# Third layer's expert lists inverted by one-hot products; rows gathered and scattered expert by expert; context keys made beside the routing

## The edit

- The masks' semaphore is now `tables`. The context's moments come first on VectorE, ahead of the rank (`dve_context3_moments`), its scaling right after the masks (`dve_context3_scaled`), its bias and gain after the counts have been copied from PSUM (`dve_context3_features`). TensorE makes the context's keys and values during the routing, and ScalarE copies them out (`act_context3`) instead of VectorE. SyncE loads the context earlier.
- Slots are inverted. Each choice's slot is split into high = slot / 128 (0 to 39) and low = slot % 128; choices past 640 get a slot that matches no column. VectorE writes a one-hot of low (128 x 32 x 128 elements, bf16), one of high times the choice's segment number plus one, and one of high times the partition number (128 x 32 x 40 each, bf16). 32 accumulating TensorE products of 128 x 128 weights and 80 columns give, for each slot, its segment and lane. `dve_rows` makes `from_row2` (which token row a slot reads) and `to_row2` (where its result goes), each a table of 128 x 40.
- SyncE copies `XN` plainly to `slots2` (2 MB), in token order, as soon as it is normalised. `pool_scatter2` and its 32 scatters are gone. For each expert GpSimd gathers 5 tiles by `from_row2` and scatters 5 result tiles to `yslots2` by `to_row2`, so that `yslots2` is in (choice, token) order: 40 gathers and 40 scatters, written out without a loop.
- `pool_gather2` and its 32 gathers are gone. SyncE reads the results of a batch by plain DMAs, 2 of 512 KB for batch 0.
- Expert 0's weights are loaded after the masks, not after the routing; `ebuf2`'s two buffers are swapped. The zero fill covers 4096 rows of `yslots2` instead of 5120 of `slots2` and 128 of `yslots2`. The three loads of the fourth layer's weights share one semaphore.

```diff
+            dve_context3_moments(v, ch)
             ch.link(V.tensor_copy(val, lg2.rearrange("p (t e) -> p t e", e=E2)))
...
-            ins.then_inc(s["masks"], 1)
-            v.wait_ge(s["masks"], 1)
+            ins.then_inc(s["tables"], 1)
+            dve_context3_scaled(v)
+            v.wait_ge(s["tables"], 1)
...
+            v.wait_ge(s["table_psum"], 1)
+            V.tensor_copy(tot, PS[:, 3, 2 * P:4 * P])
+            ch.link(V.tensor_copy(rank_here, PS[:, 2, 2 * P:4 * P]))
+            dve_context3_features(v)
             v.wait_ge(s["ediff"], 1)
...
-            ch.link(V.tensor_tensor(slot, slot, spare, ALU.subtract))
-            ch.link(V.tensor_tensor(slot, slot, place, ALU.mult))
-            ch.link(V.tensor_tensor(slot, slot, spare, ALU.add))
-            V.tensor_copy(slot_of2[:, :], slot).then_inc(s["slots"], 1)
+            ch.link(V.scalar_tensor_tensor(out=slot, in0=slot, scalar=-float(S2), in1=place, op0=ALU.add, op1=ALU.mult))
+            V.tensor_scalar(low, slot, float(S2), None, ALU.add)
+            dve_floor(ch, high, slot, P, S2 // P)
+            ch.link(V.scalar_tensor_tensor(out=low, in0=high, scalar=-float(P), in1=low, op0=ALU.mult, op1=ALU.add))
+            dve_onehots(ch, low2, high2, low, high, nseg, HI2, s["tables"])
...
+            v.wait_ge(s["table_psum"], 2)
+            dve_rows(ch, PS[:, 1, 2 * P:2 * P + 2 * HI2], HI2, 2 * NT * P, from_row2[:, :], to_row2[:, :], temp, s["slots"])
...
+        def dve_floor(ch, out_, of, unit, more=0):
+            ch.link(V.tensor_scalar(out_, of, 1.0 / unit, more - (unit - 1) / (2.0 * unit), ALU.mult, ALU.add))
+            ch.link(V.tensor_scalar(out_, out_, ROUND, None, ALU.add))
+            ch.link(V.tensor_scalar(out_, out_, ROUND, None, ALU.subtract))
+        def dve_onehots(ch, lows, highs, low, high, n, nh, signal):
+            ch.link(V.tensor_tensor(highs[:, :, 1, :], high.unsqueeze(2).to_broadcast([P, n, nh]),
+                                    counting[:, 0:nh].unsqueeze(1).to_broadcast([P, n, nh]), ALU.is_equal))
+            ch.link(V.tensor_tensor(highs[:, :, 0, :], highs[:, :, 1, :],
+                                    counting[:, 1:n + 1].unsqueeze(2).to_broadcast([P, n, nh]), ALU.mult))
+            V.tensor_scalar(highs[:, :, 1, :], highs[:, :, 1, :], lane_f, None, ALU.mult)
+            V.tensor_tensor(lows, low.unsqueeze(2).to_broadcast([P, n, P]),
+                            counting.unsqueeze(1).to_broadcast([P, n, P]), ALU.is_equal).then_inc(signal, 1)
+        def pe_rows(pe, to, lows, highs, n):
+            for i in range(n):
+                ins = nc.tensor.matmul(to, lows[:, i, :], highs[:, i].rearrange("p w h -> p (w h)"),
+                                       start=i == 0, stop=i == n - 1)
...
-        def pool_scatter2(pool):
+        def pool_moe2(pool):
+            def rows(e, g):
+                if e:
+                    pool.wait_ge(s["xT_psum"], e * 2 + (g - 1))
+                for t in range(GT2[g]):
+                    n = e * sum(GT2) + g * GT2[0] + t
+                    at_ = bass.IndirectOffsetOnAxis(ap=from_row2[:, n:n + 1], axis=0)
+                    nc.gpsimd.indirect_dma_start(out=xs[g][:, t, :], out_offset=None, in_=slots2[0:B * T, :], in_offset=at_
+                                                 ).then_inc(s[f"x{g}"], 16)
...
+            pool_norm(pool, N_CTX)
+            pool.wait_ge(s["kept"], 32)
             pool.wait_ge(s["slots"], 1)
+            rows(0, 0)
+            rows(0, 1)
             pool.wait_ge(s["slots"], 2)
+            pool.wait_ge(ld["zeroed"], 32)
+            for e in range(E2):
+                if e + 1 < E2:
+                    rows(e + 1, 0)
+                    rows(e + 1, 1)
+                store(e, 0)
+                store(e, 1)
...
+            sp.wait_ge(s2["kv_psum"], KC + B)
             sp.dma_start(ctok, ctx_in.rearrange("p (b c) -> p b c", b=B)).then_inc(ld["ctx3"], 16)
+            sp_keep2(sp)
+            sp_first2(sp)
             sp.wait_ge(done, STAGE["route2"])
             sp.dma_start(region("rows", L3ROWS), every[L3ROWS:NROWS].partition_broadcast(P)).then_inc(ld["rows"], 16)
             sp_moe2(sp)
+            for b in range(B):
+                sp_combine2(sp, b)
```

More of the change, by code:

```diff
@@ L223, in program @@
         mv_of, varp_of, rstd_of = ([scratch(QT * k) for _ in range(B)] for k in (2, 1, 1))
-        ld = sems("ld", "zeroed x ctx small w0a w0f w1a w1f w2a w3a w3b w3g stored ctx3 rows")
+        ld = sems("ld", "zeroed x ctx small w0a w0f w1a w1f w2a w3 stored ctx3 rows")
         cst = sems("const", "step ready masks shifted packed")
@@ L1613, in program @@
         sr = sems("route", "lg lg_psum")
-        s2m = sems("l2moe", "masks rank_psum diff ediff slots scattered x0 x1 xT_psum xT copied y0_stored y1_stored "
-                   "first wa wb act_in hidden o_psum")
+        s2m = sems("l2moe", "tables table_psum diff ediff slots kept x0 x1 xT_psum xT copied y0_stored "
+                   "y1_stored first back0 back1 back2 wa wb act_in hidden o_psum")
         s3m = sems("l3moe", "sig index chosen rank_psum slots scattered x0 x1 x2 w0 w1 w2 xT_psum xT copied "
@@ new lines, in pe_rows, with dve_rows @@
+        def pe_rows(pe, to, lows, highs, n):
+            for i in range(n):
+                ins = nc.tensor.matmul(to, lows[:, i, :], highs[:, i].rearrange("p w h -> p (w h)"),
+                                       start=i == 0, stop=i == n - 1)
+            return ins
+        def dve_rows(ch, psum, nh, whole, from_row, to_row, temp, signal):
+            V = nc.vector
+            rows, hole, past, away = temp(nh), temp(nh), temp(nh), temp(nh)
+            V.tensor_scalar(away, hole_u[:, 0:nh], float(whole + P), None, ALU.add)
+            ch.link(V.tensor_scalar(rows, psum[:, 0:nh], float(P), None, ALU.mult))
+            ch.link(V.tensor_tensor(rows, rows, psum[:, nh:2 * nh], ALU.add))
+            V.tensor_scalar(hole, rows, 0.0, None, ALU.is_equal)
+            dve_floor(ch, past, rows, B * T)
+            ch.link(V.scalar_tensor_tensor(out=past, in0=past, scalar=-float(B * T), in1=rows, op0=ALU.mult, op1=ALU.add))
+            V.tensor_copy(from_row, past).then_inc(signal, 1)
+            ch.link(V.tensor_tensor(hole, hole, away, ALU.mult))
+            ch.link(V.scalar_tensor_tensor(out=hole, in0=hole, scalar=-float(P), in1=rows, op0=ALU.add, op1=ALU.add))
+            V.tensor_copy(to_row, hole).then_inc(signal, 1)
@@ L1753, in dve_route2 @@
             ch.link(V.tensor_tensor(pos, pos, tot, ALU.subtract))
-            ch.link(V.tensor_tensor(pos, pos, PS[:, 0, 0:nseg * E2], ALU.add))
+            ch.link(V.tensor_tensor(pos, pos, rank_here, ALU.add))
             m4 = masks.rearrange("p (s e) -> p s e", e=E2)
@@ L1759, in dve_route2 @@
                 V.memset(first[:, e:e + 1], float(e * CAP - 1))
-            spare = temp(nseg)
-            ch.link(V.tensor_copy(spare, spare_u[:, :]))
             ch.link(V.tensor_tensor(pos, pos, masks, ALU.mult))
@@ L1950, in sp_moe2, with gathered2, sp_combine2 @@
                                  ).then_inc((s["wa"], s["wb"])[i], 16)
-            rows(E2 - 1)
+        HOMES2 = [[(0, 0, 4, region("PT", 0, 4 * C)), (1, 0, 4, region("PT", 4 * C, 4 * C))],
+                  [(0, 0, 4, x1s[1].rearrange("p t c -> p (t c)")), (1, 0, 4, xns[1].rearrange("p t c -> p (t c)"))]
+                  ] + 2 * [[(0, 0, 4, region("rows", 0, 4 * C)), (1, 0, 2, region("rows", 4 * C, 2 * C)),
+                            (1, 2, 2, region("ctx", 0, 2 * C))]]
+        def gathered2(b):
+            return len(HOMES2[b]) * 16
+        def sp_combine2(sp, b):
+            if b == 0:
+                for g in range(2):
+                    sp.wait_ge(s2m[f"y{g}_stored"], E2 * GT2[g] * 16)
+            if b == 3:
+                sp.wait_ge(s2m["first"], 2 * 2 + 2)
+            for k, t, n, home in HOMES2[b]:
+                sp.dma_start(home.rearrange("p (t c) -> p t c", c=C),
+                             kept_rows(yslots2, k * NT + b * QT + t, n)).then_inc(s2m[f"back{min(b, 2)}"], 16)
         def pe_moe2(pe):
@@ L2056, in dve_combine2 @@
             v.wait_ge(s["first"], 2 * b + 2)
-        def pool_scatter2(pool):
-            s = s2m
-            pool.wait_ge(ld["zeroed"], 48)
-            pool.wait_ge(xf["xn_ready"], J_F + B)
-            pool.wait_ge(s["slots"], 1)
-            for k in range(2):
-                for t in range(NT):
-                    if k == 0 and t == QT:
-                        pool_norm(pool, N_CTX)
-                    at_ = bass.IndirectOffsetOnAxis(ap=slot_of2[:, k * NT + t:k * NT + t + 1], axis=0)
-                    nc.gpsimd.indirect_dma_start(out=slots2, out_offset=at_, in_=XN[:, t, :], in_offset=None
-                                                 ).then_inc(s["scattered"], 16)
@@ new lines, in store @@
+            def store(e, g):
+                pool.wait_ge(s["copied"], e * 5 + (1 + (3, 5)[g]))
+                for t in range(GT2[g]):
```

(5 more changed lines are left out.)

172 lines of the change are left out of this document (86 added, 86 removed).

## What the kernel has to compute

```python
logits = xt @ w_g                                  # 2048 x 8
top_v, top_i = jax.lax.top_k(logits, TOP_K)        # 2 of 8, softmax over the two
exp_mask = jnp.transpose(jax.nn.one_hot(top_i, N_EXP, dtype=jnp.int32), (1, 0, 2))
exp_rank = jnp.cumsum(exp_mask.reshape(TOP_K * T, N_EXP), axis=0) - 1
exp_mask = exp_mask * (exp_rank < cap)             # cap = 640
exp_batches = jnp.einsum('tec,td->ecd', sec_mask, xt)
h = jax.nn.gelu(jnp.einsum('ecd,edf->ecf', exp_batches, c_fc), approximate=False)
exp_out = jnp.einsum('ecf,efd->ecd', h, c_proj)
out = cb_weight.reshape(T, N_EXP * cap) @ exp_out.reshape(N_EXP * cap, d)
# fourth layer, cross attention: yn = layernorm(context); k = yn @ wk; v = yn @ wv
```

## Where the time went without the edit

| what | value |
|---|---|
| median of 3 runs | 2856.97 us |
| lowest, highest | 2855.2, 2863.26 us |
| span of the profiled execution | 2967.7 us |
| TensorE busy | 2448.3 us, 82% of the span |
| VectorE, ScalarE, GpSimd busy | 1310.7, 889.4, 661.7 us |
| routing of the third layer (first instruction to `slot_of2`) | 961.8 to 978.2 us |
| from there to the first turn of rows on TensorE | 978.2 to 1025.5 us |
| experts of the third layer | 1028.1 to 1315.1 us |
| from the last down product to TensorE's first work in `l3a` | 1315.0 to 1344.8 us |

### Profiler output for the unedited kernel

The page is one execution under the profiler, slowest core; times in us unless marked ns, Lnnn a source line. Parts: engine busy times, 40 slices in busy tenths (PEclk is TensorE's granted clock), DMA queues, the critical chain, the costliest instruction groups (busy, mean ns, idle before and its releaser), DMA issues.

```text
span 2967.7 us, 32107 instructions
## 1 busy us (share of the span) xinstructions
PE 2448.3 (82%) x11498; PEld 1620.8 (55%) x11498; DVE 1310.7 (44%) x2761; ACT 889.4 (30%) x1980; POOL 661.7 (22%) x747
## 2 busy tenths in 40 slices
PE   6898888988798399977899799999883299999925
PEld 3455654555366177753446564446562168888703
DVE  6664366634565311116573536573536023333204
ACT  3453244623341022214553225562210011111100
POOL 3052230122022400013111310002202602222360
PEclk9999999998898599988999999999885699999967
DMA  9000000000002322200000000000002225555330
GB/s 360 22 1 1 1 1 1 1 1 0 8 1 111 142 93 95 92 32 18 11 15 1 1 1 1 1 1 0 1 1 96 103 70 199 199 199 199 133 97 28
DMA packets 64402, 173.28 MB, mean 58 GB/s; under 512 B 6608, under 2 KB 45136, under 8 KB 56208
## 3 DMA queue, kind: packets, MB, share of 16 engines
q0 software_dynamic: 21280, 95.11, 9.3%
q1 hardware_dynamic: 43008, 76.66, 7.2%
HBM read 121.81 MB, written 49.94 MB: 58 GB/s over the span
## 4 chain that ended last, share of the span: by engine, by line
PE 71%; DVE 14%; another core or an unknown queue 5%; issue 4%; ACT 4%; POOL 1%; DMA 0%; DVEq 0%; ACTq 0%; SPq 0%; POOLq 0%
PE PS L2201 8%; PE PS L982 6%; PE PS L973 6%; PE PS L576 6%; PE PS L1976 5%; PE PS L1990 5%; PE PS L2215 4%; PE PS L606 4%; PE PS L932 3%; PE PS L517 3%; PE PS L556 2%; PE PS L2116 2%; DVE arena L680 2%; PE PS L763 2%
## 5 line engine op out<-in xcount | busy, mean ns | idle before, releaser
L637 ACT ACTIVATE arena<-PS,arena 128x512 f32<-128x512 f32 (+3 forms) x512 | 306.4, 606 | 208.8 <-DVE arena L680 169.5
L680 DVE TENSOR_REDUCE arena<-PS 128x1 f32<-128x512 f32 (+3 forms) x512 | 273.0, 583 | 141.2 <-PE PS L582 85.0
L576 PE MATMUL PS<-arena 64*128 64x512 f32 (+3 forms) x1024 | 294.5, 567 | 31.2 <-ACT arena L637 20.0
L2201 PE MATMUL PS<-arena 128*128 128x256 f32 (+1 forms) x1128 | 252.1, 379 | 0.9 <-DVE arena L2239 0.9
L2201 PEld LDWEIGHTS PS<-arena 128*128 128x128 f32 (+1 forms) x1128 | 203.4, 180 | 40.7 <-issue 1.1
L288 POOL TENSOR_TENSOR arena<-arena 128x4 f32<-128x4 f32 x41 | 47.1, 1148 | 724.1 <-DVE arena L299 432.7
L2116 PE MATMUL PS<-arena 128*128 (+1 forms) x192 | 98.4, 668 | 116.0 <-issue 93.8
L606 PE MATMUL PS<-arena 128*128 128x128 f32 x1280 | 172.0, 279 | 17.7 <-ACT arena L637 12.8
L576 PEld LDWEIGHTS PS<-arena 64*128 64x128 f32 x1024 | 104.0, 187 | 144.3 <-ACT arena L637 94.3
L606 PEld LDWEIGHTS PS<-arena 128*128 128x128 f32 x1280 | 138.8, 142 | 72.6 <-ACT arena L637 45.0
L861 POOL TENSOR_TENSOR arena<-arena 128x512 f32<-128x512 f32 (+2 forms) x108 | 89.1, 828 | 382.3 <-ACT arena L832 376.6
(11 more groups left out here) (348 smaller groups left out, 3962.0 us busy)
## 6 DMA issues: line engine op xcount, KB each, us to landing
arena<-e SPq DMA_DIRECT2D x8, 2048.0 KB
arena<-slots SPq DMA_DIRECT2D x55, 256.0 KB, 2.7
yslots<-arena POOLq DMA_DIRECT2D x55, 256.0 KB, 7.8
slots<-zeros SPq DMA_DIRECT2D x1, 12032.0 KB, 40.2
slots<-zeros SPq DMA_DIRECT2D x1, 5120.0 KB, 35.1
arena<-w3a SPq DMA_DIRECT2D x1, 4106.0 KB, 13.6
arena<-w3b SPq DMA_DIRECT2D x1, 3593.0 KB, 21.8
arena<-slots SPq DMA_DIRECT2D x8, 384.0 KB, 8.8
```

What stands on the lines that cost most here:

```text
L576: ins = nc.tensor.matmul(PS[:, hh, 0:w], q[:, t * P:(t + 1) * P], k[:, 0:w], start=True, stop=not cfg["causal"])
L637: nc.scalar.activation(PRB[m % 6][:, 0:w], PS[:, hh, 0:w], ACT.Exp, bias=nmax[:, m:m + 1], accum_out=rsum[:, col:col + 1]).then_inc(s["pro ...
L680: nc.vector.tensor_reduce(nmax[:, m:m + 1], PS[:, hh, 0:w], AX, ALU.max, negate=True).then_inc(s["nmax"], 1)
L2201: ins = nc.tensor.matmul(PS[0:n, 2 * c + up, 0:BN], wbuf3[i][:, off:off + n], xsT3[i][:, k, :], start=k == 0, stop=k == KC - 1)
```

## Timing with the edit

Change in run time: -1.2%.

The changed kernel takes 2823.56 us, median of 4 runs (2821.12 to 2827.73); the kernel before took 2858.09 us in the same session (2855.2 to 2863.26, 4 runs). The ratio is 0.9875, 95% interval 0.9861 to 0.9889: 34.5 us less. The direction held, the size did not.

What follows compares the result with a forecast made beforehand. It took 32 serial indirect DMAs to bound the stage before the experts: first gap 36.7 us gained less 19.0 of longer routing, 17.7 net, plus 6.2 in the last gap, 23.9 off 2856.97 gives 2833.1 us; range 2823 to 2846.

Steps and rivals of the forecast that it cites:

- What bounds it: Between routing and experts: 32 indirect DMAs issued one after another set the stage, not bytes; 47.25 us to first turn.
- Routing chain: From the last logits to the table: VectorE and TensorE work in series grows by 19.0 us.
- the 32 products: TensorE's bf16 products for the slot table: 4.5 us, between 3.1 (loads alone) and 6.9 (f32 price).
- Landing of the gathers: Expert 0's third gather lands 6.5 us after its start, beside SyncE's loads; ends 2.8 and 7.8.
- rival 4: Expert loop starves, TensorE waiting for gathered rows at expert turns; a 22 us landing costs 28, time 2861; chance 0.04.
- Context beside the routing at nothing but its VectorE share: In the routing, TensorE's and ScalarE's context work hides; VectorE pays moments 1.5, scaling 0.2, bias and gain 0.81 us.
- Expert loop at 0: GpSimd's 10 indirect DMAs per expert take 13 of 36 us; slack over 10 us, cost 0.
- Last gap: From the last expert's store to the first combining: 8.8 us instead of 15.0, a gain of 6.2 us.
- Rival 2: Last gap stays because batch 0's reads share the engines with batches 1 and 2: 2839.3 us; chance 0.11.
- Rival 3: Costs below those taken: gathers unloaded (-3.7), one-hots and products cheaper (-2), best last read (-1.3): 2826.1 us; chance 0.13.
- First products run slow ... so I leave that: First expert products run slow until TensorE's clock rises, 12.27 us, now as then; no change counted.
- everything else is as before: Outside the two gaps and the VectorE chain between them and the logits, no time changes.

Runs made afterwards that it cites:

- e4: The changed kernel with SyncE's loads of the rows (1 MB) and expert 1's weights (2 MB) held until expert 0's five gathers landed: 2819.8 us, ratio 0.9862.
- e9: The changed kernel with the context's moments, scaling, bias, gain, turns and products put after the routing again: 2829.07 us, ratio 0.9916.
- e1: The kernel before, unchanged, run again for a second profile: 2854.3 us, span 2852.4 us.

## Review

### Why the prediction was right and wrong

- **What bounds it** held: the 32 scatters in line were the first gap, and with them gone the VectorE chain is most of it (32.1 of 45.7 us).
- **Routing chain** (+19.0 forecast). Moments 1.4 for 1.5; scaling hid entirely (its 0.2 was not paid; VectorE reads the counts at once); copies, bias, gain and shares 2.2 for 2.4; one-hots 7.9 us (983.36 to 991.30) for 8.2; the lists' arithmetic 1.7 for 1.7. The table stands 32.1 us behind the last logits' copy, 35.4 forecast. The mis-sized term, 2.2 of these 3.3 us, is the 32 products: 2.31 us against 4.5, and below the stated end of 3.1, which had taken the weight load's mixed-clock price of 98 ns as a floor. They took 72 ns each at a granted clock of 0.50.
- **Landing of the gathers** (6.5 forecast, between 2.8 and 7.8). It took 9.75 us, above the upper end; e4 shows that all of the excess over 2.86 is the loads started at the same time. The trace of before had warned of it: plain reads of 384 KB (L1944), issued right behind a weight load though on its queue, landed after 8.9 us, above the 7.8 taken as the upper end. And the reading set against rival 4, scatters beside 5 MB of loads and the last landed in 2.4 us, mixed two times: the DMA engines carry 348 GB/s from 979 to 997 us, and only 128 GB/s from 997 to 1020, so the last scatter landed with the loads gone. This error of 3.3 us and that of the table, 3.3 the other way, cancel: the first turn came 45.7 us behind the last logits' copy, where the forecast had 45.9. The sum was right to 0.3 us and two of its terms were not.
- **Context beside the routing at nothing but its VectorE share**: right, 2.2 us by e9 for 2.5 forecast (1.5, 0.2 and 0.8).
- **Expert loop at 0**: right, 289.1 for 289.6 us. Rival 4, starvation, did not occur: TensorE is 286.5 of 290 us busy.
- **Last gap** 6.2 forecast, 6.1 measured (16.1 to 10.0 in after's first profile). From the first scatter's start it took 9.3 us (1298.86 to 1308.13) for 8.8: two reads took 5.5 us from issue to combining for 5.0. Rival 2 did not occur, although batches 1 and 2 stand right behind.
- **Rival 3**, 2826.1 us, came nearest to the time, and not by its reasons: of its terms only the products came out clearly short; gathers and last read went the other way.
- **"First products run slow ... so I leave that"**: right, 12.74 us for 12.27.
- **The step that failed** is the sentence that everything else is as before. Its code is; its time is not. The sum put the fourth layer's stage (907.4 us in its trace) and the end at no change and, the gathers apart, gave no reason for it but the code, and 7.7 and 2.3 us of the 34.5 came from there. In the stage TensorE's 3744 products took 792.9 us instead of 800.9, by its granted clock. Why the two kernels without a delay fall into different patterns of the clock stays open. A range that let the stage behind the edit move by its spread (899 to 907 us here) would have held the result.

### What to carry to other kernels

Behind an edit that shifts a long stage in time, allow the clock's scatter of that stage, here up to 8 us of 900, in the range; and compare TensorE's busy time for the same count of products before crediting a code change with it. Hold large loads back until the few small gathers that the next stage waits for have landed; the traces showed 6.9 us in that stage for two waits, though not clear of noise in the whole kernel's time. Read more than one profile of each kernel before a stage of 900 us is compared. A sum that comes out right can hide two wrong terms: read each of them in the trace after.

### What the runs showed of the hardware

- 128 rows of 1 KB gathered by GpSimd land in 2.86 us alone and 9.75 us beside 3 MB of SyncE's loads, although their issue began at the same time as the loads' (996.40 against 996.15 and 996.52).
- More work made the kernel no slower: +2.5 us in series gave 0.9988 (0.9979 to 0.9997). The products' time in the stage behind was 799.1 us in the one profile of it, 800.9 in e1, which is 1.8 of the 2.5 us. The Trainium skill, "TensorE: Matmul & The Clock Gate", section "Part 1: The HAM clock gate (the "warmup" mystery)", says that the number of slow products varies from run to run, because the window in which activity is watched runs on and a kernel's start does not reset it, and puts the penalty under 1% of a typical span. The traces agree with the size and not fully with the rest: the stage of before came out within 0.6 us of itself in two profiles, that of after within 1.6. The size here is 8.0 us of TensorE's time (792.9 to 800.9), 0.3% of the span, and that is a quarter of this change's gain.
- 1280 elements of bf16 by a scalar took 0.55 us, and `tensor_tensor` of the same size 1.49 us, both written to bf16 from a bf16 first input; comparing broadcast f32 into bf16 took 4.42 us for 4096 elements, the price of f32 out.
- 32 bf16 products with 128 x 128 weights, a new one each, and 80 columns took 2.31 us, 72 ns each, at a granted clock of 0.50 (1.2 GHz).
